# One schedule for attention and routed feed-forward, with tiles from step 30 and first-layer weights streamed from HBM

## The edit

The two blocks become one. All steps are written out one after the other, without hardware loops. Tile i has its first layer in step 30 + i, so steps up to 29 hold attention only, the last items of attention share their steps with the first tiles, and the remaining steps hold tiles only. There is no plan after the last item: in each step VectorE picks the next tile, from the expert with the most rows not yet given out. The first-layer weights of a tile (1 MB) are loaded from HBM into one of three buffers; second-layer weights of all experts stay in SBUF. The scattered row carries its inverse standard deviation and shift, so a tile does not compute them again. PSUM is divided anew: one tile of four banks for scores, and one bank each for hidden values, for weighed values, for projection, query transposes and logits, and for the second layer. Within the attention step the order of operations on each engine changes too.

```diff
-LOOP_A = (2, 6)
-LOOP_F = (1, 9)
+LEAD = 30
+PICK_AHEAD = 3
+AFTER_A = NB + 1
+FIRST, LAST = -7, max(LEAD + TILES + 2, NB + 5)
...
-        psum_s = ctx.enter_context(nc.psum_tensor("scores", [P, H, P], F32))
-        psum_r = [ctx.enter_context(nc.psum_tensor(f"transfer{i}", [P, 512], F32)) for i in range(2)]
-        psum_m = [ctx.enter_context(nc.psum_tensor(f"sums{i}", [P, 512], F32)) for i in range(2)]
+        bank_s = ctx.enter_context(nc.psum_tensor("scores", [P, H, P], F32))
+        bank_h = ctx.enter_context(nc.psum_tensor("hidden", [P, 4, P], F32))
+        bank_v = ctx.enter_context(nc.psum_tensor("weighed", [P, 512], F32))
+        bank_m = ctx.enter_context(nc.psum_tensor("mixed", [P, 512], F32))
+        bank_y = ctx.enter_context(nc.psum_tensor("second", [P, 512], F32))
...
+                if s.has_tile(-2):                                   # SyncE
+                    i = s.tile(-2)
+                    if i >= 3:
+                        sp.wait_ge(hid_done, 2 * (i - 2))
+                    e = sp.value_load(tile_expert[0:1, i:i + 1], min_val=0, max_val=E - 1)
+                    sp.dma_start(w1_now[i % 3][:, :, :].rearrange("p k f -> p (k f)"),
+                                 w1_rows[bass.ds(e, 1)].rearrange("a p f -> (a p) f")).then_inc(w1_in[i % 3], 16)
...
```

More of the change, by code:

```diff
@@ L50 @@
 CONST_WIDTH = 0
-for _name, _n in (("ident", P), ("before", P), ("region", E), ("taken_first", E), ("count_back", E), ("expert", E),
-                  ("full_rows", TOK // P), ("tile", TILES), ("tile_row", TILES), ("lane", 1), ("power", 1), ("round", 1),
-                  ("part0", 1), ("part1", 1), ("part2", 1)):
+for _name, _n in (("ident", P), ("before", P), ("taken_first", E), ("given_first", E), ("expert", E),
+                  ("lane", 1), ("power", 1), ("round", 1), ("part0", 1), ("part1", 1), ("part2", 1)):
@@ L54 @@
     CONST_COLS[_name] = (CONST_WIDTH, CONST_WIDTH + _n)
     CONST_WIDTH += _n
-RING = (("q", -3), ("n", 3), ("o", 1))
-UNROLL = 4
-FIRST_A, LAST_A = -7, NB + 4
-LOOP_A = (2, 6)
-FIRST_F, LAST_F = -3, TILES + 1
-LOOP_F = (1, 9)
-def uses_before(step):
-    return sum(1 for s in range(FIRST_A, step) for _, lag in RING if 0 <= s - lag < NB)
-STEADY = uses_before(UNROLL * LOOP_A[0]) - len(RING) * UNROLL * LOOP_A[0]
+LEAD = 30
+PICK_AHEAD = 3
+FULL_TILES = TILES - 2 * E + 2
+AFTER_A = NB + 1
+FIRST, LAST = -7, max(LEAD + TILES + 2, NB + 5)
@@ L92, in turn @@
[L92 to L107, removed]
@@ L110, in walk, with has_tile, tile @@
[L110 to L118, removed]
+    def has_tile(self, lag, least=0):
+        return least <= self.number - LEAD - lag < TILES
+    def tile(self, lag):
+        return self.number - LEAD - lag
@@ L121, in spread, with turn_in_y_bank, second_half_apart, banks_of_tiles_free @@
+    def turn_in_y_bank(self):
+        return self.number < AFTER_A
+    def second_half_apart(self):
+        return self.number >= NB
+    def banks_of_tiles_free(self):
+        return self.number < LEAD
 def spread(ap, axis, n):
@@ L171, in build @@
         wr_sb = sb("wr_sb", [P, KC, E], F32)
+        b_r_sb = sb("b_r_sb", [P, E], F32)
         b1_sb = sb("b1_sb", [P, E, FC], F32)
-        w_sb = sb("w_sb", [P, 4 * E, F], F32)
-        taken = sb("taken", [P, E], BF16)
+        b2_sb = sb("b2_sb", [P, E, D], F32)
+        w2_sb = sb("w2_sb", [P, 2 * E, F], F32)
+        x_sb = [sb(f"x_sb{i}", [P, D], F32) for i in range(4)]
+        q_pad = [sb(f"q_pad{i}", [P, PER, GROUPS, ROWS], F32) for i in range(2)]
+        q_t = [sb(f"q_t{i}", [P, PER, P], F32) for i in range(4)]
@@ new lines, in build @@
+        k_t = [sb(f"k_t{i}", [P, PER, P], F32) for i in range(4)]
+        smax = sb("smax", [P, GROUPS, ROWS], F32)
+        p_t = sb("p_t", [P, H, P], F32)
+        v_one = [sb(f"v_one{i}", [P, H, DH + 1], F32) for i in range(2)]
+        xr_sb = [sb(f"xr_sb{i}", [P, D], F32) for i in range(2)]
+        pv_t = sb("pv_t", [P, H // 4, P], F32)
+        o_sb = sb("o_sb", [P, H, DH], F32)
+        o_t = sb("o_t", [P, KC, P], F32)
+        row = [sb(f"row{i}", [P, ROW], F32) for i in range(4)]
+        x2n = sb("x2n", [P, D], F32)
@@ new lines, in build @@
+        x2n_t = sb("x2n_t", [P, KC, P], F32)
+        st1, st2 = sb("st1", [P, 6], F32), sb("st2", [P, 6], F32)
+        mv1, mv2 = ([sb(f"mv{n}{i}", [P, 2], F32) for i in range(2)] for n in (1, 2))
+        ve1, ve2 = ([sb(f"ve{n}{i}", [P, 1], F32) for i in range(2)] for n in (1, 2))
+        rs1 = [sb(f"rs1{i}", [P, 1], F32) for i in range(2)]
+        nm1 = [sb(f"nm1{i}", [P, 1], F32) for i in range(2)]
+        recip = sb("recip", [P, H], F32)
+        logits = sb("logits", [P, E], F32)
+        top = sb("top", [P, E], F32)
@@ new lines, in build @@
+        top_at = sb("top_at", [P, E], U32)
+        top_f = sb("top_f", [P, 1], F32)
+        hot = [sb(f"hot{i}", [P, E], BF16) for i in range(2)]
+        spot_x = sb("spot_x", [P, E], F32)
+        spot_f = sb("spot_f", [P, 1], F32)
+        spot_i = [sb(f"spot_i{i}", [P, 1], U32) for i in range(4)]
+        taken = sb("taken", [P, E], BF16)
+        given = sb("given", [P, E], F32)
+        final = sb("final", [P, E], F32)
+        avail = sb("avail", [P, E], F32)
+        most = sb("most", [P, E], F32)
@@ new lines, in rounds, with pad_experts, _, step @@
+        def rounds(item, n):
+            return item // n
+        def pad_experts(queue, which):
+            queue.wait_ge(pads_placed, 1)
+            for e in which:
+                first = queue.value_load(pad_row[0:1, e:e + 1], min_val=0, max_val=SPARE)
+                queue.dma_start(routed[bass.ds(first, P), :], pad[:, :]).then_inc(pads_out, 16)
+        block = ctx.enter_context(nc.Block())
+        @block.sync
+        def _(sp):
+            def step(s):
+                if s.has_tile(-2):
+                    i = s.tile(-2)
+                    sp.wait_ge(picked, 2 * (i + 1))
+                    for r in range(4):
+                        seen = rounds(min(s.item(7), NB - 1) - r, 4) + 1
+                        sp.wait_ge(row_out[r], 16 * seen)
+                    if i >= 4:
+                        sp.wait_ge(y_read, 2 * (i - 3))
+                    if i >= FULL_TILES:
+                        sp.wait_ge(pads_out, 16 * E)
+                        sp.wait_ge(spare_written, 16)
+                    first = sp.value_load(tile_row[0:1, i:i + 1], min_val=0, max_val=SPARE)
+                    sp.dma_start(t_in[i % 4][:, :], routed[bass.ds(first, P), :]).then_inc(t_loaded[i % 4], 16)
+                if s.has(-7):
+                    b = s.item(-7)
+                    if b >= 4:
+                        sp.wait_ge(norm1, b - 3)
+                    sp.dma_start(x_sb[b % 4][:, :], x_rows[b * P:b * P + P, :]).then_inc(x_in[b % 4], 16)
+                    if b == 0:
+                        sp.dma_start(cst[:, :], consts).then_inc(cst_in, 16)
+                if s.has(-3):
+                    b = s.item(-3)
+                    if b >= 4:
+                        sp.wait_ge(shifted_done, b - 3)
+                    sp.dma_start(k_t[b % 4][:, :, :].rearrange("p g s -> p (g s)"),
+                                 ctx_heads[b * P:b * P + P, :]).then_inc(k_in[b % 4], 16)
+                if s.has(0):
+                    b = s.item(0)
+                    if b >= 2:
+                        sp.wait_ge(pv_done, b - 1)
+                    sp.dma_start(v_one[b % 2][:, :, :].rearrange("p h e -> p (h e)"),
+                                 ctx_rows[b * P:b * P + P, :]).then_inc(v_in[b % 2], 16)
+                if s.has(1):
+                    b = s.item(1)
+                    if b >= 2:
+                        sp.wait_ge(x2_done, b - 1)
+                    sp.dma_start(xr_sb[b % 2][:, :], x_rows[b * P:b * P + P, :]).then_inc(xr_in[b % 2], 16)
+                if 0 <= s.number < 2 * E:
+                    sp.dma_start(w2_sb[:, s.number, :], w2_chunks[s.number]).then_inc(w2_in, 16)
+                if s.number == 2:
+                    sp.wait_ge(consts_set, CONSTS_SET)
+                    sp.dma_start(routed[SPARE:SPARE + P, :], pad[:, :]).then_inc(spare_written, 16)
+                if s.number == LEAD - 4:
+                    sp.dma_start(b2_sb[:, :, :].rearrange("p e d -> p (e d)"), spread(b2, 0, P)).then_inc(b2_in, 16)
+                if s.has_tile(-2):
+                    i = s.tile(-2)
+                    if i >= 3:
[3 more added lines that the diff above has]
+                                 w1_rows[bass.ds(e, 1)].rearrange("a p f -> (a p) f")).then_inc(w1_in[i % 3], 16)
+                if s.item(5) == NB:
+                    pad_experts(sp, range(0, E, 2))
+            for n in range(FIRST, LAST + 1):
+                step(Step(n))
@@ new lines, in _, with turn, pairings, first_layer @@
+        @block.tensor
+        def _(pe):
+            pe.wait_ge(cst_in, 16)
+            pe.wait_ge(consts_in, CONSTS_IN)
+            pe.wait_ge(consts_set, CONSTS_SET)
+            def turn(bank, first, parts):
```

(185 more changed lines are left out.)

920 lines of the change are left out of this document (343 added, 577 removed).

## What the kernel has to compute

```python
# layer 1: attention of x (normalised) over ctx, H = 16 heads, d = 16
q, k, v = heads(layernorm(x)) * d**-0.25, heads(ctx) * d**-0.25, heads(ctx)
w = softmax(einsum("bthd,bshd->bhts", q, k))
x = x + einsum("bhts,bshd->bthd", w, v).reshape(B, T, W) @ w_proj.T + b_proj
# layer 2: feed-forward, top-1 routing over 8 experts
n = layernorm(x)
e = argmax(n @ Wr.T + br)
x = x + relu(n @ W1[e].T + b1[e]) @ W2[e].T + b2[e]
```

## The kernel as it stood

| what | value |
|---|---|
| time, median of 3 | 579.71 us |
| the profiled execution's own time | 581.87 us |
| its span | 579.9 us |
| TensorE (PE) busy | 508.8 us, 88% |
| VectorE (DVE) busy | 317.0 us, 55% |
| ScalarE (ACT) busy | 249.4 us, 43% |
| GpSimd (POOL) busy | 157.4 us, 27% |
| share of the chain that ended last: PE, ACT, DVE, DMA | 79%, 10%, 3%, 3% |
| PE busy from 150 to 200 us (attention) | 44.23 of 50 us, clock 1.00 |
| PE busy from 270 to 280 us (between the stages) | 1.22 of 10 us, clock 0.50 |
| PE busy from 400 to 500 us (tiles) | 100.00 of 100 us, clock 1.00 |
| moved from and to HBM | 45.14 MB read, 10.82 MB written |

### Profiler output for the unedited kernel

One profiled execution on the slowest core, in us unless ns is written; L12 is line 12 of the kernel. 1 busy time (PEld: TensorE's weight loads), 2 busy tenths in 40 slices (PEclk: granted clock), 3 DMA queues, 4 the chain that ended last, 5 costly groups with the idle time before them and its releaser, 6 DMA issues.

```text
span 579.9 us, 16873 instructions
## 1 busy us (share of the span) xinstructions
PE 508.8 (88%) x5791; PEld 451.5 (78%) x5792; DVE 317.0 (55%) x1096; ACT 249.4 (43%) x576; POOL 157.4 (27%) x284
## 2 busy tenths in 40 slices
PE   1689988888888899874299999999999999999995
PEld 0567777777777777753289999999999999999994
DVE  5567777777777777734454444444444444444420
ACT  2346666666666666531033333333333333333331
POOL 3111333333333332223012222222222222222211
PEclk9799999999999999975599999999999999999999
DMA  3456655565665655511501111111111111111000
GB/s 108 128 167 169 187 184 185 183 183 183 183 183 180 187 169 167 167 49 47 190 21 38 37 38 37 34 37 35 37 35 37 36 37 37 31 37 34 28 5 0
DMA packets 34661, 55.56 MB, mean 96 GB/s; under 512 B 5309, under 2 KB 24256, under 8 KB 34496
## 3 DMA queue, kind: packets, MB, share of 16 engines
q1 hardware_dynamic: 29664, 45.41, 26.4%
q0 software_dynamic: 3408, 8.66, 3.9%
q10 hardware_dynamic: 1552, 1.00, 0.7%
HBM read 45.14 MB, written 10.82 MB: 96 GB/s over the span
## 4 chain that ended last, share of the span: by engine, by line
PE 79%; ACT 10%; DVE 3%; DMA 3%; issue 2%; ACTq 1%; POOL 1%; SPq 0%; POOLq 0%; DVEq 0%
PE scores L763 24%; PE sums L753 23%; PE scores L402 13%; ACT p_t L372 10%; PE sums L416 5%; PE sums L423 5%; PE sums L473 3%; PE transfer L394 2%; PE transfer L738 2%; DVE smax L519 1%; PE sums L421 1%; DMA routed<-row,spot_i 1%; DMA b_sb<-in_b_cols 1%; ACTq L249 0%; DMA routed<-pad 0%
## 5 line engine op out<-in xcount | busy, mean ns | idle before, releaser
L723 ACT ACTIVATE hid<-scores,b_now 128x128 f32<-128x128 f32 x312 | 88.8, 368 | 178.7 <-PE scores L763 178.7
L763 PEld LDWEIGHTS scores<-t_nt,w_now 128*128 128x128 f32 x1248 | 147.2, 194 | 2.8 <-ACT t_nt L714 0.9
L763 PE MATMUL scores<-t_nt,w_now 128*128 128x128 f32 x1248 | 147.6, 277 | 0.5 <-ACT t_nt L714 0.5
L753 PE MATMUL sums<-w_sb,hid 128*128 x624 | 141.2, 379 | 0.7 <-ACT hid L723 0.7
L753 PEld LDWEIGHTS sums<-w_sb,hid 128*128 128x128 f32 x624 | 115.5, 190 | 15.0 <-issue 0.9
L782 DVE COPY w_now<-w_sb 128x2048 f32 x39 | 47.9, 1228 | 98.0 <-PE scores L763 94.3
L519 DVE TENSOR_REDUCE smax<-scores 128x16 f32<-128x2048 f32 x32 | 73.3, 2292 | 41.0 <-PE scores L402 41.0
L372 ACT ACTIVATE p_t<-scores 128x2048 f32<-128x2048 f32 x32 | 60.1, 1877 | 55.1 <-PE scores L402 55.1
L696 POOL TENSOR_TENSOR rs<-ve,cst 128x1 f32<-128x1 f32 x39 | 22.0, 564 | 208.9 <-DVE ve L801 208.9
L402 PE MATMUL scores<-k_t,q_t 32*128 32x128 f32 x1024 | 39.4, 292 | 23.2 <-ACT p_t L372 23.2
L402 PEld LDWEIGHTS scores<-k_t,q_t 32*128 32x128 f32 x1024 | 33.4, 194 | 30.7 <-issue 17.1
(11 more groups left out here) (103 smaller groups left out, 618.2 us busy)
## 6 DMA issues: line engine op xcount, KB each, us to landing
w_sb<-in_experts SPq DMA_DIRECT2D x32, 512.0 KB, 4.5
k_t<-in_ctx_heads SPq DMA_DIRECT2D x32, 256.0 KB, 2.9
t_in<-routed SPq DMA_DIRECT2D x39, 136.0 KB, 2.2
v_one<-in_ctx_rows SPq DMA_DIRECT2D x32, 136.0 KB, 2.9
x_sb<-in_x SPq DMA_DIRECT2D x32, 128.0 KB, 2.1
xr_sb<-in_x SPq DMA_DIRECT2D x32, 128.0 KB, 3.3
b_sb<-in_b SPq DMA_DIRECT2D x1, 1024.0 KB, 5.2
routed<-pad SPq DMA_DIRECT2D x5, 136.0 KB, 2.2
```

What stands on the lines that cost most here:

```text
L723: act.activation(hid[p][:, c, :], psum_s[:, FC * p + c, :], ACT.Relu, bias=b1_now[p][:, c:c + 1]).then_inc(hid_read, 1)
L753: last = pe.matmul(psum_m[p][:, 0:D], hid[p][:, c, :], w2, start=(c == 0), stop=(c == FC - 1))
L763: last = pe.matmul(psum_s[:, FC * p + c, :], w_now[p][:, k, P * c:P * c + P], t_nt[p][:, k, :], start=(k == 0), stop=(k == KC - 1))
```

## Expected

Attention was taken as bound by a ring through TensorE and VectorE, feed-forward tiles by TensorE, with a 42.6 us hole between. Sum: 579.7 - 28 (hole) + 8 (attention order) + 3 (hidden bank) = 563 us, range 548 to 580.

## Timing with the edit

The edit saved 2.6% of the run time.

The changed kernel took 564.25 us (median of 4, 562.85 to 565.35) against 579.34 us of the kernel before: a ratio of 0.974, with a 95% interval of 0.970 to 0.977. Run once more later, beside other runs of the kernel before, it took 566.89 us, a ratio of 0.980 (0.975 to 0.984).

A forecast was written before the change was run, and what follows sets the result against it.

The forecast's parts named there:

- The gain of the hole: Between attention's last scatter and the first tile's first matmul: most of 42.6 us removed, gaining about 28 us.
- The drain's own matmuls and waits: Attention's remaining matmuls between the first tiles, plus waits in steps sharing single PSUM banks: estimated to keep 15 us.
- planning, padding and loading: Work following attention's drain, before the first tile: named as parts of the 42.6 us gap, without sizes of their own.
- the reordered attention step: Projection moves from beside the maximum to beside the exponential: about 0.25 us a step more, 8 us over 30 steps.
- the single hidden bank: One PSUM bank for the first half of each feed-forward tile: may cost 0.1 us a tile, some 3 us.
- the streamed weights: Weights loaded per feed-forward tile, 1 MB in 7.24 us: should arrive in time, two tiles ahead.
- The rival: Attention steps some 0.9 us longer from TensorE's wait for VectorE, mixed steps serial: about 588 us; chance of slower 0.14.

## Review

### Why the prediction was right

**The main cause of the gain is that the hole between attention and tiles is closed, by a short hand-over and by tiles that run beside attention's drain; a slower attention step gives a part of it back.** Before, 42.6 us lay between the last scatter that the chain passes and the first tile's first matmul. TensorE was busy for 20.0 of them, at a mean granted clock of 0.60. The change took the kernel from 579.3 to 564.3 us (566.9 us when run again). With the tiles held back until attention had drained, it took 574.3 us, a ratio of 0.994 to the kernel before instead of 0.974 or 0.980, so 8 to 12 us of the gain are the mixing itself.

**The gain of the hole was forecast as 28 us, and came out at 25.6.** That is what the profiles show between item 29's exponential and the end of the last matmul (336.3 us before, 310.7 after). With the projection put back ahead of the shifted scores the same stretch is 308.7 us, a gain of 27.7 us, so most of what is missing from the 28 us was lost to the changed order at the first mixed step. The profiled execution of the kernel before was 2.5 us over the median, so all these gains may be some 2 us too large. The run times divide the gain: with the attention step put back in its old order and the tiles held back, the kernel was 1.5% faster than before (a ratio of 0.985), and the mixing made it another 2.7% faster (0.985 to 0.958), 8.7 and 15.8 us of 579. The 8.7 us contain a program end that became 2.65 us longer, and some 2.5 us that attention won (item 29's exponential at 234.03 instead of 236.53); 8.7 + 2.65 - 2.5 + 15.8 = 24.7 us, where the profiles have 27.7. The drain's own matmuls and waits were forecast as 15 us; seven tiles that stand among them took 66.2 us instead of 50.7, so 15.5 us.

**A part of what mixing gives is TensorE's clock, of which the prediction does not speak.** In the kernel before the granted clock was 0.50 from 254.0 to 286.7 us, and TensorE was busy for 13.3 of these 32.7 us; in the changed kernel it was 1.00 from 260 to 310 us, while the same drain ran between tiles. The projection of an item took 1.72 us in that stretch and 0.87 us at full clock; if that held for all of it, the 13.3 us would have been up to 6.7 us less at full clock, which is an estimate. With the tiles held back the clock was 0.50 again from 268 to 280 us. No run separates the clock from the filling of the waits.

**The hand-over counted for more than the forecast said in words.** The prediction named planning, padding and loading only as parts of the hole. In the chain of the kernel before 13.8 us lie between the last count of tokens and the first tile; with the tiles held back to step 37 it is 2.7 us, because each tile is picked three steps ahead and its loads are issued ahead of that count. Mixing tiles into the steps that still have full attention gave nothing on balance: with the first tile three steps later, behind the last exponential, the kernel took 566.1 us, between the two results of the changed kernel (564.3 and 566.9).

**That the reordered attention step would cost was right, and so was its mechanism; that its size came out near the forecast is in part luck.** Forecast were 0.25 us a step and 8 us in all, on top of a step of 7.38 us. With the projection back ahead of the shifted scores, the step went from 7.42 to 7.21 us, and the kernel from 564.3 to 554.3 us. In the changed order the scores start 0.64 us after the exponential's end, behind the projection and behind the query's transposes, which waited for VectorE's sum of the projection; in the old order it is 0.06 us.

The step of 7.38 us, though, is found only in the 16 steps of the old hardware loop; where the kernel before is written out, its step is 7.20 us. In the loop TensorE starts the scores 0.23 us after the exponential's end, outside it 0.04 us after; why, the trace does not show. So the order costs 0.21 us a step against the same order written out, some 6 us over 29 steps, and writing the loop out gives some 2.9 us back (16 times 0.18), a term that the prediction does not have. Between the exponentials of items 3 and 29 the changed kernel took 4.0 us more than the kernel before (194.0 against 190.0), 0.9 of them in one step of 8.34 us. The other 2.7 us of the 6.7 by which item 29 was later arose before item 3, where kernels whose attention is the same came some 2 us apart.

By the runs the changed order made 9 to 13 us of 579 in all (ratios of 0.974 and 0.980 against 0.958 with the old order). The steps are some 6 us of it. At the first mixed step, further, TensorE stood still for 1.65 us, waiting for VectorE; its granted clock then fell from 1.00 to 0.50 for some microseconds, and the next exponential came 9.68 us after the last, against 7.59 us with the old order, where the clock stayed at 1.00.

Ranks and logits lie in the same PSUM bank as the projection. The Trainium skill says, on the page "PSUM — Partial Sum Buffer" under "PSUM bank collisions raise a hardware error", that two engines must not be in one bank and quadrant of partitions at once, even at different bytes. No run here shows such an error. In the run that put the projection back, VectorE's reads of ranks were held until the projection had ended; VectorE stood idle there for 0.61 us a step, off the path. The shared bank does not call for the changed order: in the kernel before, the three shared a bank as well, with the projection ahead and VectorE adding it up before it read ranks and logits.

**Two small terms were wrong.** The 3 us for the single hidden bank did not come: a tile takes 7.24 us as before, with TensorE busy throughout. The end of the program, which was not in the sum, became 2.65 us longer: from the last matmul to the end are 9.7 us instead of 7.05, and 9.6 to 9.7 in every kernel of these runs that is written as one program. All of it lies behind the last scatter's instruction; what it is made of, the trace does not show, and it stays open. Against the forecast the profiles have the tiles 3 us lower, the hole's gain 2.4 us smaller, attention 1.3 us less late (6.7 us instead of 8) and the end 2.65 us longer: -3 + 2.4 - 1.3 + 2.65 = 0.75 us, so errors of single terms cancelled, and the sum came out nearer than its terms.

**That the streamed weights would come in time was right.** With 36 of the 39 loads of 1 MB left out, the kernel took 565.9 us. The load's 5.1 us from issue to landing lies inside a tile's 7.24 us.

**The rival, a time of about 588 us (0.9 us more in each attention step, and mixed steps that run one part after the other), failed on two counts.** The attention step lost 0.21 us and not 0.9. The mixed steps did better than one part after the other, though with full attention not by much: the second tile's first matmul comes 12.8 us after the first tile's, against 14.7 us for a tile and an attention step in turn. From there the first matmuls of the next tiles follow by 11.6, 11.1, 8.0, 8.0, 7.3 and 7.3 us, because beside the drain's waits TensorE had tiles to work on.

### What to carry to other kernels

Where two stages follow each other, look at the chain between the last work of the one and the first of the other, and divide it in two: what only hands over (counting, planning, padding, loading) can be done ahead, piece by piece, and what drains can be filled with work of the next stage. When operations move in a step that is a ring through several engines, put each where its window has room: here about 1 us of projection cost 0.35 us a step beside the maximum, where VectorE takes 2.29 us, and 0.58 us beside the exponential of 1.88 us. Before a step is compared, look whether it lies in a loop: here the same step took 7.38 us in a hardware loop and 7.20 us written out. A new schedule should be taken apart by its terms: one of these was 10 us against the change, and undoing it alone made the kernel 4.2% faster than before instead of 2.6%.

### What the runs showed of the hardware that was not expected

A pause of 1.65 us on TensorE, at the first mixed step, was followed by a fall of the granted clock to 0.50 in the changed kernel (2.29 us busy between 244 and 248 us); in the kernel with the projection put back, with pauses of 0.76 and 1.06 us there (2.28 us busy between 236 and 240 us), the clock stayed at 1.00. The same pause can go either way. In the changed kernel's first profiled execution TensorE waits for a tile's rows before this matmul, and the clock stays at 1.00:

```profile
286.93 1.99 PE L476 MATMUL second<-w_sb,hid 128*128 x8 [1.67 <-ACT t_nt L434]
```

In its second execution the same matmuls follow the same pause, and the clock is 0.54 from 288 to 290 us:

```profile
287.17 2.83 PE L476 MATMUL second<-w_sb,hid 128*128 x8 [1.66 <-ACT t_nt L434]
```

So neither the length of the pause nor the program decides it alone; what does, these runs do not show.

Moving 1 MB from HBM for every tile, some 180 GB/s in the tile stage instead of 36, left TensorE's tiles at 7.24 us.
